# Inputs and weights laid out at the launch, a prologue without transposes, and mixing factors on GpSimd

### What does this kernel compute?

```python
q = _heads(hs @ Wq.T + bq); k = _heads(hs @ Wk.T + bk); v = _heads(hs @ Wv.T + bv)
eq = _heads(hs @ Weq.T + beq); ek = _heads(hs @ Wek.T + bek)
scores = einsum('bhqd,bhkd->bhqk', q, k) * SCALE
esc = einsum('bhqd,bhkd->bhqk', eq, ek) * (1.0 / sqrt(HD)) * decay
attn = softmax(scores + ENT * esc)
amps = sigmoid(hs @ amp_w.T + amp_b)
phases = tanh(hs @ ph_w.T + ph_b) * pi
sup = einsum('bhsd,hod->bhso', v, mix_w) + mix_b
mixed = v + SUP * a * cos(p) * sup + SUP * a * sin(p) * roll(sup, 1, axis=-1)
ctx = einsum('bhqk,bhkd->bhqd', attn, mixed)
res = hs + (ctx @ Wo.T + bo)
...
x = _layernorm(x + self_attention(x))
x = _layernorm(x + cross_attention(x, ctx_1024))
x = _layernorm(x + experts(x))
```

### What does the change do?

The host hands over every input in the layout in which it is used: weights turned and packed into four tensors, all row biases in one long row, x and the context turned, x also by tokens, the experts' weights with long rows. The weight transposes, the transposes of x and context and their copies are gone. The load of x by tokens, the packed later weights, the context and the experts' weights move behind parts of the loop. GpSimd clears both `stk` buffers first, works out the mixing factors, and makes the two residual sums (`base`) in four pieces in the slots of batches 2 and 3. The three products and the additions of `vsz` stay, with eight banks in place of four, and ScalarE loads the table of Exp ahead of the first exponent.

```diff
-        wn = sb("wn", [128, 10, D])
-        gates_n = sb("gates_n", [48, D])
...
-        wqk1 = sb("wqk1", [128, 2, 2, HD, H])
+        first_w = sb("first_w", [128, 4 * D + 8])
+        wqk1 = first_w[:, 0:4 * D].rearrange("p (s e f h) -> p s e f h", s=2, e=2, h=H)
+        bias_t = first_w[:, 4 * D:4 * D + 8]
+        sup_w = sb("sup_w", [128, 2, D])
         wall = sb("wall", [128, VSZ])
-        wo_t = sb("wo_t", [128, D])
-        xw_t = sb("xw_t", [128, 4, D])
-        gate_t = sb("gate_t", [128, NE])
-        bias_t = sb("bias_t", [128, 8])
+        late_w = sb("late_w", [128, 5 * D + NE])
...
-        PE_QK, PE_BIAS, PE_W, PE_MIX, PE_SUP, PE_VSZ, PE_C = 1, 2, 5, 6, 10, 10, 26
-        PE_V2 = PE_C + 4
-        PE_X = (3, 7, 8, 9)
-        DV_BIAS, DV_QK, DV_COLS, DV_MIX, DV_SUP, DV_WALL = 2, 6, 11, 12, 24, 28
+        DV_WALL = 2
         DV_END = DV_WALL + NB
-        X_BANK, C_BANK = (4, 5, 7, 4), (5, 7, 4, 5)
+        V_BANK = (0, 1, 2, 5) * 3 + (4, 7, 3, 4)
         RT_STEPS = 22
...
-            sp.dma_start(ident[:], k["ident"]).then_inc(in_const, 16)
-            def load_x(c, done):
...
-                             a["ctx_1024"][4 * c:4 * c + 4].rearrange("b t d -> t b d")).then_inc(in_c, 16)
+            sp.dma_start(first_w[:], k["first_w"]).then_inc(in_qk, 16)
+            sp.dma_start(sup_w[:].rearrange("p a n -> p (a n)"), k["sup_w"]).then_inc(in_w, 16)
+            sp.dma_start(wall[:, D:VSZ], k["wall"]).then_inc(in_w, 16)
+            sp.dma_start(rows[:], k["rows"].broadcast_to([128, ROWS])).then_inc(in_rows, 16)
+            sp.dma_start(x_t[:, TC:NB * S], k["x_t"][:, TC:NB * S]).then_inc(in_x, 16)
+            def load_c(c):
+                sp.dma_start(c_t[:, TC * c:TC * c + TC], k["c_t"][:, TC * c:TC * c + TC]).then_inc(in_c, 16)
             def load_ffn():
-                sp.dma_start(w1[:].rearrange("p (e i) -> p e i", e=NE),
-                             a["L0_ffn_w1"].rearrange("e h i -> h e i")).then_inc(in_ffn, 16)
-                sp.dma_start(w3[:].rearrange("p (e i) -> p e i", e=NE),
-                             a["L0_ffn_w3"].rearrange("e h i -> h e i")).then_inc(in_ffn, 16)
-                sp.dma_start(w2[:], a["L0_ffn_w2"].rearrange("(c e) i h -> (e i) c h", e=2)).then_inc(in_ffn, 16)
+                sp.dma_start(w1[:], k["w1"]).then_inc(in_ffn, 16)
+                sp.dma_start(w3[:], k["w3"]).then_inc(in_ffn, 16)
+                sp.dma_start(w2[:].rearrange("p c n -> p (c n)"), k["w2"]).then_inc(in_ffn, 16)
...
             spill(L1, Batch(0, 0))
-            pair1(0)
-            load_ffn()
-            with sp.Fori(1, NB // 2 - 1) as p:
+            sp.wait_ge(zeroed[0], 1)
+            stack1(Batch(0, 0), 0)
+            stack1(Batch(0, 0), 1)
+            spill(L1, Batch(0, 1))
+            sp.wait_ge(zeroed[1], 1)
+            stack1(Batch(0, 1), 0)
+            spill(L1, Batch(1, 0))
+            stack1(Batch(0, 1), 1)
+            sp.dma_start(x_tok[:].rearrange("p b n -> p (b n)"), k["x_tok"]).then_inc(in_xt, 16)
+            sp.dma_start(late_w[:], k["late_w"]).then_inc(in_late, 16)
+            pair1(1)
+            load_c(0)
+            load_c(1)
+            pair1(2)
+            load_c(2)
+            load_c(3)
+            with sp.Fori(3, NB // 2 - 1) as p:
                 pair1(p)
             pair1(NB // 2 - 1)
...
             spill(L2, Batch2(0, 0))
+            load_ffn()
             quad2(0)
...
-            def rows(dst, src):
-                n = src.shape[0]
...
-            pool.memset(zero_col[:], 0.0)
             for p in range(2):
-                pool.memset(vmix[p][:, :, 0:3:2, HD:2 * HD], 1.0)
-                pool.memset(vmix[p][:, :, 1, :], 0.0)
+                pool.memset(stk[p][:].rearrange("p a h u t -> p (a h u t)").bitcast(F32), 0.0).then_inc(zeroed[p], 1)
+            def constants():
+                pool.memset(minus_half[:], -0.5)
+                pool.memset(eps_col[:], EPS)
+                pool.memset(zero_col[:], 0.0)
+                for p in range(2):
+                    pool.memset(vmix[p][:, :, 0:3:2, HD:2 * HD], 1.0)
+                    pool.memset(vmix[p][:, :, 1, :], 0.0)
...
+            def mixing_factors():
+                pool.wait_ge(gate_step, 5)
+                pool.tensor_scalar(ph_t[:, 5], ph_t[:, 0], SUP / 2, SUP / 2, ALU.mult, ALU.add).then_inc(gate_step, 1)
+                pool.tensor_tensor(ph_t[:, 3], ph_t[:, 2], ph_t[:, 2], ALU.mult).then_inc(gate_step, 1)
+                pool.wait_ge(gate_step, 7)
+                pool.tensor_tensor(ph_t[:, 4], ph_t[:, 2], ph_t[:, 4], ALU.mult).then_inc(gate_step, 1)
+                pool.tensor_scalar(ph_t[:, 3], ph_t[:, 3], -2.0, 1.0, ALU.mult, ALU.add).then_inc(gate_step, 1)
+                pool.wait_ge(gate_step, 9)
+                pool.tensor_tensor(ph_t[:, 1], ph_t[:, 4], ph_t[:, 5], ALU.mult).then_inc(gate_step, 1)
+                pool.tensor_tensor(coef[:, 0], ph_t[:, 3], ph_t[:, 5], ALU.mult).then_inc(gate_step, 1)
+                pool.wait_ge(gate_step, 11)
+                pool.tensor_scalar(coef[:, 1], ph_t[:, 1], 2.0, None, ALU.mult).then_inc(gate_step, 1)
+                pool.wait_ge(gate_step, 12)
             def mix_values(b):
                 if isinstance(b.n, int) and b.n == 0:
-                    pool.wait_ge(gate_step, 12)
+                    mixing_factors()
...
+            def base(lo, hi):
+                rows_ = slice(lo, hi)
+                pool.tensor_tensor(xb_all[:, rows_, :], x_tok[:, rows_, :],
+                                   bo1.unsqueeze(1).broadcast_to([128, hi - lo, D]), ALU.add).then_inc(pool_set, 1)
+                pool.tensor_tensor(xl_all[:, rows_, :], x_tok[:, rows_, :],
+                                   ln_b.unsqueeze(1).broadcast_to([128, hi - lo, D]), ALU.add).then_inc(pool_set, 1)
+            remainder(L1, Batch(0, 0))
+            lowest(L1, Batch(0, 0))
+            remainder(L1, Batch(0, 1))
+            lowest(L1, Batch(0, 1))
+            constants()
             slot1(0, 0)
-            pool.wait_ge(in_rows, 9 * 16)
-            pool.wait_ge(in_x0, 16)
...
-                               ALU.add).then_inc(pool_set, 1)
             slot1(0, 1)
-            pair1(1)
+            pool.wait_ge(in_rows, 16)
+            pool.wait_ge(in_xt, 16)
+            slot1(1, 0)
+            base(0, 4)
+            base(4, 8)
+            slot1(1, 1)
+            base(8, 12)
+            base(12, NB)
             pair1(2)
             pair1(3)
...
-            pe.wait_ge(in_const, 16)
-            pe.wait_ge(in_qk, 4 * 16)
...
+            pe.wait_ge(in_qk, 16)
             pe.wait_ge(in_x0, 16)
-            turn_x(0)
-            pe.wait_ge(dve_set, DV_QK)
-            pe.wait_ge(act_set, 1)
             project1(Batch(0, 0), 0)
             project1(Batch(0, 0), 1)
-            pe.wait_ge(in_w, 6 * 16)
-            pe.wait_ge(in_small, 5 * 16)
...
-            pe.transpose(bank[2][:, 256:304], gates_n[:], ident[0:48, 0:48]).then_inc(pe_set, 1)
+            pe.wait_ge(in_w, 2 * 16)
+            pe.matmul(bank[0][:, 0:128], sup_w[:, 0, :], sup_w[:, 1, :], start=True, stop=True)
+            pe.matmul(bank[0][:, 128:256], bias_t[:, 6:7].broadcast_to([128, 128]), sup_w[:, 1, :],
+                      start=True, stop=True).then_inc(pe_set, 1)
             project1(Batch(0, 1), 0)
             project1(Batch(0, 1), 1)
-            pe.wait_ge(dve_set, DV_MIX)
-            pe.transpose(bank[3][:, 0:128], mix_bd_n[:].rearrange("p h f -> p (h f)"), ident[:]).then_inc(pe_set, 1)
...
             pe.wait_ge(dve_set, DV_WALL)
-            pe.wait_ge(act_set, 4)
             for b in range(NB):
-                if b >= 4:
+                if b == 4:
+                    pe.wait_ge(in_x, 16)
+                if b >= 4 and b < 12:
                     pe.wait_ge(dve_set, DV_WALL + b - 3)
-                pe.matmul(bank[b % 4][:, 0:VSZ], x_t[:, 128 * b:128 * b + 128], wall[:],
+                if b == 15:
+                    pe.wait_ge(dve_set, DV_WALL + 13)
+                pe.matmul(bank[V_BANK[b]][:, 0:VSZ], x_t[:, 128 * b:128 * b + 128], wall[:],
                           start=True, stop=True).then_inc(pe_set, 1)
-                if b == 7:
+                if b == 5:
+                    project1(Batch(1, 0), 0)
+                    project1(Batch(1, 0), 1)
+                if b == 11:
                     project1(Batch(1, 1), 0)
                     project1(Batch(1, 1), 1)
-            pe.wait_ge(in_c, 4 * 16)
-            for c in range(4):
...
-            pe.wait_ge(act_set, 8)
+            pe.wait_ge(dve_set, DV_WALL + 12)
+            pe.wait_ge(in_const, 16)
...
                 if (n, g) == (13, 0):
+                    pe.wait_ge(in_c, 4 * 16)
...
             pair1(1)
+            pe.wait_ge(in_late, 16)
...
+            act.dma_start(x_t[:, 0:TC], k["x_t"][:, 0:TC]).then_inc(in_x0, 16)
+            act.dma_start(ident[:], k["ident"]).then_inc(in_const, 16)
```

(165 more changed lines are left out.)

116 lines of the change are left out of this document (1 added, 115 removed).

### What did one profiled run look like?

How to read it: one execution, slowest core, us unless ns; L and a number is a source line. 1 busy time by engine, 2 the same in 40 slices (tenths; PEclk the granted TensorE clock), 3 DMA queues, 4 the chain that set the end, 5 groups by cost and what they waited for, 6 DMA issues and landing times.

```text
span 382.7 us, 11549 instructions
## 1 busy us (share of the span) xinstructions
PE 339.9 (89%) x3556; PEld 264.8 (69%) x3556; DVE 270.0 (71%) x1247; ACT 222.7 (58%) x527; POOL 217.4 (57%) x405
## 2 busy tenths in 40 slices
PE   2876899999998998987889899999989999999992
PEld 1764687877777786875768688888755766565661
DVE  5733899999999989986647567777956259444444
ACT  1446488888999986867587566765553342222120
POOL 8667354688888887687873234330115355454551
PEclk9989589999999999999699899999999999999997
DMA  6989958888888898714654746565016410533411
GB/s 127 228 207 216 195 139 208 217 184 205 184 184 172 204 212 197 136 38 98 150 133 103 150 107 144 125 149 103 2 61 200 135 55 0 131 124 120 130 27 27
DMA packets 76927, 52.89 MB, mean 138 GB/s; under 512 B 34448, under 2 KB 68064, under 8 KB 76880
## 3 DMA queue, kind: packets, MB, share of 16 engines
q1 hardware_dynamic: 75840, 51.73, 57.1%
q0 software_dynamic: 512, 0.48, 1.0%
q10 hardware_dynamic: 528, 0.10, 0.1%
HBM read 32.24 MB, written 20.05 MB: 137 GB/s over the span
## 4 chain that ended last, share of the span: by engine, by line
issue 27%; PE 27%; POOL 23%; DVE 10%; ACT 5%; DMA 4%; SPq 2%; POOLq 1%; ACTq 0%; DVEq 0%
PE bank L1047 4%; PE bank L1051 4%; POOL rest L484 4%; POOL parts L490 4%; PE bank L1060 4%; POOL rstd L531 3%; DMA stk<-parts_dram 3%; PE bank L923 3%; PE bank L680 2%; PE bank L730 1%; POOL mixc L511 1%; SPq L361 1%; POOL gained L538 1%; PE bank L787 1%; DVE bank L1480 1%
## 5 line engine op out<-in xcount | busy, mean ns | idle before, releaser
L1480 DVE CUSTOM_DVE_ANT_0 bank<-bank,decayed_e 128x128 f32<-128x128 f32 x256 | 67.0, 323 | 1.0 <-issue 0.5
L649 POOL TENSOR_TENSOR stk<-stk 128x512 f32<-128x512 f32 x32 | 40.6, 1270 | 38.5 <-ACT stk L1354 35.8
L1491 DVE TENSOR_REDUCE top<-bank 128x4 bf16<-128x512 f32 x64 | 43.9, 687 | 22.4 <-PE bank L741 22.0
L1158 ACT ACTIVATE prob_t<-bank 128x512 f32<-128x512 f32 x64 | 38.7, 605 | 31.6 <-PE bank L770 31.1
L484 POOL TENSOR_TENSOR rest<-pf,parts 128x512 f32<-128x512 f32 (+1 forms) x32 | 29.2, 914 | 38.0 <-ACT parts L1137 37.7
L1354 ACT ACTIVATE stk<-bank 128x512 f32<-128x512 f32 x32 | 19.1, 597 | 53.6 <-PE bank L1047 53.6
L1148 ACT ACTIVATE prob<-bank 128x512 f32<-128x512 f32 x64 | 39.2, 613 | 18.2 <-PE bank L720 17.6
L1734 DVE TENSOR_TENSOR stk<-bank,stk 128x512 f32<-128x512 f32 x32 | 22.0, 691 | 39.1 <-POOL stk L649 38.0
L787 PE MATMUL bank<-prob_t,vmix 128*32 128x128 f32 x1024 | 43.0, 281 | 5.9 <-ACT pvs L1182 5.9
L490 POOL TENSOR_TENSOR parts<-rest,parts 128x512 bf16<-128x512 f32 (+1 forms) x32 | 29.3, 915 | 28.9 <-ACT parts L1141 28.7
L1468 DVE TENSOR_TENSOR decayed_e<-bank,decay 128x512 f32<-128x512 f32 x64 | 43.8, 685 | 0.5 <-issue 0.3
(11 more groups left out here) (201 smaller groups left out, 801.4 us busy)
## 6 DMA issues: line engine op xcount, KB each, us to landing
stk<-parts_dram SPq DMA_DIRECT2D x32, 384.0 KB, 5.3
stk<-shares_dram SPq DMA_DIRECT2D x64, 128.0 KB, 3.1
parts_dram<-parts SPq DMA_DIRECT2D x32, 192.0 KB, 2.4
parts_dram<-parts SPq DMA_DIRECT2D x48, 128.0 KB, 2.6
stk<-parts_dram SPq DMA_DIRECT2D x32, 192.0 KB, 3.7
parts_dram<-parts SPq DMA_DIRECT2D x32, 96.0 KB, 2.0
parts_dram<-parts SPq DMA_DIRECT2D x48, 64.0 KB, 1.8
w<-in_L_ffn_w_dram SPq DMA_DIRECT2D x3, 512.0 KB, 9.3
```

Source lines behind the costliest of these rows:

```text
L649: pool.tensor_tensor(h1[kk % 2], sg[kk % 2], share[kk], ALU.mult).then_inc(weighted, 1)
L1480: m = dve.tensor_tensor_reduce(out=bank[g % 2][:, 128 * j:128 * j + 128], in0=bank[g % 2][:, 128 * j:128 * j + 128], in1=decayed_e[:, g % ...
L1491: dve.tensor_reduce(top[:, b.par, GH * g:GH * g + GH], bank[S2_BANK[g % 2]][:].rearrange("p (h t) -> p h t", h=GH), AX.X, ALU.max).then_in ...
```

### How long did it take before?

| | before |
|---|---|
| median of 3 runs | 384.11 us (382.1 to 384.95) |
| profiled execution, its own time | 384.47 us |
| its span in the profile | 382.7 us |
| granted TensorE clock, mean | 0.958 |
| TensorE, VectorE, ScalarE, GpSimd busy | 89%, 71%, 58%, 57% |
| TensorE, VectorE, GpSimd busy in 0 to 40 us | 25.6, 20.6, 29.6 us |
| TensorE, VectorE, ScalarE, GpSimd busy in 100 to 150 us | 47.3, 47.3, 44.2, 42.6 us |
| DMA engines' mean busy share, 100 to 150 us and 200 to 300 us | 0.89 and 0.50 |
| granted clock in 30 to 40, 40 to 50 and 50 to 60 us | 0.82, 0.50, 1.00 |
| store of parts, 192 KB, and stacking read, 384 KB, issue to landing | 2.4 and 5.3 us (medians) |
| Tanh, Abs and Sin of the factors on ScalarE | 32.9 to 36.3 us |
| load of the experts' weights, 3 x 512 KB | 9.3 us each (median) |

### Did it help?

Faster: a run takes 1.0% less time than it did.

| | before | changed |
|---|---|---|
| median, 20 runs each | 383.25 us (379.74 to 385.35) | 379.64 us (376.66 to 382.47) |
| ratio of the times, 95% interval | | 0.990 (0.9878 to 0.9921) |
| profiled execution, its own time | 384.47 us | 378.75 us |
| span, mean granted clock | 382.7 us, 0.958 | 376.3 us, 0.963 |

By the medians the kernel became 3.6 us faster, 0.9%; the interval says 0.8 to 1.2%. So the sum by stages is read from the traces and the size of the whole from the medians.

A forecast was written before the change was run, and what follows sets the result against it. Behind the first slots TensorE and VectorE were taken as busy 47 of 50 us with unchanged work, so the gain lay in the prologue. 384.1 - 14 - 1.5 + 2 = 370.6 us, range 364.5 to 377.0 us.

The forecast's parts named there:

- The start of the first exponents: Prologue of layer 1: first exponent at about 28 us, 14 us earlier than before; the second gains 1 to 2 us more.
- the value chain: Prologue: 16 products with projections between them, about 12 us once x lands at roughly 11 us, ending near 22 to 23 us.
- The chain that makes the stacked operands: Prologue: GpSimd clears buffers to about 8.5 us, then subtraction, copy, store and stacked read, ending at about 20 us.
- The half clock comes again, earlier: Early layer 1: the stretch of half clock, at 40 to 50 us before, was expected again, only earlier.
- I count 2 us lost: Loop: residual sums on GpSimd and later loads beside busy DMA engines, less the moved experts' weights, cost 2 us.
- The strongest way to the other side: Loop: sums, factors and loads push stacked operands of several batches late, giving about 388 us; chance of slower 0.02.

### Why was the prediction wrong?

**Main cause of the outcome.** The change won 15.0 us by the second exponent of layer 1 and lost 7.3 us of it at 50 to 63 us. The change had moved the eight residual sums, 10 us of GpSimd work, into two slots behind a late load, so the eighth ended at 57.03 us; VectorE stood still for 6.4 us in a wait for all eight, in front of a residual that reads the first alone. Both the wide wait and the block of sums count: with that wait loosened to the first sum the kernel took 375.0 us (ScalarE then waited for batch parts that GpSimd made behind the sums), with the sums spread over four slots as well 372.9 us, and with load and sums back in the prologue 375.7 us (its interval just touches that of the changed kernel), against 379.6 us as changed. The intervals of the first two overlap; their traces part them, with exponents in the middle of layer 1 that came 10.2 and 13.2 us earlier than before, against 7.3 us as changed. Another 3.0 us went at the change of layers, where ScalarE waited 3.9 us for the last stores in place of 2.4 us and the clock fell behind it; with that wait split, on top of the spread sums, the kernel took 369.4 us.

**The start of the first exponents: right.** The first exponent was forecast at about 28 us, 14 us earlier, and came at 28.3 us, 13.7 us earlier. The products of the value chain were to end near 22 to 23 us and ended at 22.4 us, with the first scores at 22.3 us. The chain that makes the stacked operands was put at about 20 us, which was too early: its first read was issued at 17.2 us, and a read took 5.0 us (median), so by estimate it landed at about 22 us, too, and the number did not suffer. The second exponent was to win 1 to 2 us more and won 1.35 us more; 0.9 us of the lead went again at the fifth exponent.

**The half clock comes again, earlier: right.** The granted clock was 0.77 in 30 to 40 us, where before it was 0.50 in 40 to 50 us. By windows of 1 us the stretch at 0.50 was also shorter, 28 to 34 us in place of 37 to 50 us.

**"I count 2 us lost": this step failed.** The prediction set 2 us against the gain for everything that had moved into the loop, the sums and the loads. It took the sums as work to be fitted in beside GpSimd's own. It did not ask who waits for them. VectorE's wait for all eight stood in the diff, and what was missing was an end time: GpSimd could start on these slots only behind the load of x by tokens, at 38.8 us, then had two slots of its own work and eight sums of 1.27 us to do, which led to 57.0 us, while VectorE reached its wait three slots of some 9 us after its first unit, at 50.7 us. The term measured 7.3 us, not 2, with the clock's fall behind it. With the change of layers (3.0 us, below) and the 0.9 us at the fifth exponent, 11.2 us were lost against a gain of 15.0 us; at the end of layer 1 the kernel was still 4.6 us ahead of before, since it also won 0.7 us on the way, and the medians moved by 3.6 us. The prediction gave 0.94 to more than 1% faster; the interval, 0.8 to 1.2%, lies on both sides of that bound.

**The strongest way to the other side: right about the sums, wrong in its mechanism.** It had the sums, the factors and the loads make the stacked operands of several batches late, to about 388 us. The place of the factors hardly mattered: with them back on VectorE the kernel took 378.4 us, which cannot be told from 379.6 us. The loads did not keep the lead from living once the sums were spread: it stayed at 14.0 us for 15 us behind the place of the hole. What hurt was the block of sums on GpSimd, through a wait wider than what it guards and behind that through the parts of one batch.

**Not thought of: the change of layers.** The prediction took everything behind the first slots as unchanged. The wait for the last stores was there before and got 1.5 us longer; the clock, which had stayed full through 2.4 us of waiting, fell after 3.9 us and took another 1.5 us. That second part does not always follow the longer wait: with the mixing factors back on VectorE, and with load and sums back in the prologue, ScalarE waited 3.7 and 3.5 us there, the clock stayed full, and 1.3 and 1.1 us went in place of 3.0. Why the stores landed later is only seen in part: from the end of the last parts to the release it was 4.6 us before and 5.9 us now, and one of the five issues on SyncE took 1.83 us, which among the same five in the kernel before was at most 0.76 us. In the four other kernels that kept this wait the stretch took 5.5 to 5.9 us, again with one or two of the five issues at 1.1 to 1.9 us. What makes an issue slow was not tried.

**Left open.** The lead grows by 1.7 us from the end of layer 1 to the end of layer 2 (4.6 to 6.3 us), and by 0.8 to 2.3 us in the traces of the five experiments, all against the one profile of before; whether that is the later load of the experts' weights (5.0 us each in place of 9.3, medians) or that one execution cannot be said.

On GpSimd's price for the sums the Trainium skill has a row: in the page "GPSIMD Engine Reference", section "Elementwise — side-by-side cycle accounting", an addition of two float32 operands of 2048 elements takes 4497 ns on GpSimd and 2293 ns on VectorE. The traces agree for GpSimd, with 4538 ns for the sum of 2048 elements before the change; no run here shows the figure for VectorE. A piece of 512 takes about 1.27 us there; on VectorE a product of that shape, with one operand in PSUM, took 0.69 us.

### What carries over to other kernels?

When a change moves work later, look for every wait on it and write down for each what it really reads; a wait for "all of it" that cost nothing at the start can become the critical path. Count a filler engine by its end time against the slot where the first reader stands, not by its busy share. And follow a lead unit by unit between two traces: it shows the places where a gain is handed back, also far from the change.

### What did the runs show of the hardware that was not expected?

- A pause can cost more than its length. Behind the hole of 6.4 us the second exponent came another 1.2 us late, and behind 3.9 us at the change of layers another 1.5 us went, with the granted clock at 0.50 each time; 2.4 us of waiting at the same place before the change left it at 1.00.
- Pauses of nearly one length ended differently: at the change of layers the clock fell to 0.50 behind 2.79 us of idle TensorE in one kernel and stayed at 1.00 behind 2.85 us in another.
- The profile gives "issue" and no releaser for VectorE's longest wait behind the prologue, 6.36 us, where the semaphore was waited for ahead of a block of units. Only the other engine's timeline named it, with an end 0.05 us before VectorE's start.
- The experts' weights, 512 KB each, landed in 5.0 us (median of three) with long rows in the source and in 9.3 us with short ones (64 or 128 elements of float32), though at different times of the kernel, so the rows are not shown to be the cause.
